# One GAT layer and one gated conv/message layer on 8 cores: new orders of the same calls on four engines, GpSimd's padding memsets right behind its identity

### What is the reference?

```python
    def _L0_gnn_ref(input, adj, W, a):
        ALPHA = 0.2
        NEG = -9000000000000000.0
        F_out = W.shape[1]
        h = input @ W
        a1 = a[:F_out, 0]
        a2 = a[F_out:, 0]
        s = jnp.einsum('bnf,f->bn', h, a1 + a2)
        e = jax.nn.leaky_relu(s, ALPHA)[:, :, None]
        logits = jnp.where(adj > 0, e, NEG)
        att = jax.nn.softmax(logits, axis=2)
        h_prime = jnp.einsum('bij,bjf->bif', att, h)
        return jax.nn.elu(h_prime)
    def _L1_gnn_ref(x, mask, w_se, b_se, conv1_w, bn1_g, bn1_b, bn1_m, bn1_v, conv2_w, bn2_g, bn2_b, bn2_m, bn2_v, w_msg, b_msg, w_ih, b_ih, w_hh, b_hh):
        DIM = 128
        EPS = 1e-05
        def _bn(h, g, b, m, v):
            scale = g / jnp.sqrt(v + EPS)
            return h * scale[None, :, None] + (b - m * scale)[None, :, None]
        def _conv1d(h, w, pad):
            return lax.conv_general_dilated(h, w, window_strides=(1,), padding=[(pad, pad)], dimension_numbers=('NCH', 'OIH', 'NCH'))
        d = x.shape[-1]
        xc = jnp.transpose(x, (0, 2, 1))
        h = _bn(_conv1d(xc, conv1_w, 0), bn1_g, bn1_b, bn1_m, bn1_v)
        h = jax.nn.relu(h)
        h = _bn(_conv1d(h, conv2_w, 8), bn2_g, bn2_b, bn2_m, bn2_v)
        x_conv = jnp.transpose(jax.nn.relu(h + xc), (0, 2, 1))
        s = x @ w_se.T + b_se
        sq = jnp.sum(s * s, axis=-1)
        dist = sq[:, :, None] + sq[:, None, :] - 2.0 * jnp.einsum('bnd,bmd->bnm', s, s)
        A = jnp.exp(-dist) * mask
        msg = jax.nn.relu(x @ w_msg.T + b_msg)
        x_nmp = jnp.einsum('bnm,bmd->bnd', A, msg)
        x_in = jnp.concatenate([x_conv, x_nmp], axis=-1)
        gi = x_in @ w_ih.T + b_ih
        gh = x @ w_hh.T + b_hh
        gi_r, gi_z, gi_n = (gi[..., :d], gi[..., d:2 * d], gi[..., 2 * d:])
        gh_r, gh_z, gh_n = (gh[..., :d], gh[..., d:2 * d], gh[..., 2 * d:])
        r = jax.nn.sigmoid(gi_r + gh_r)
        z = jax.nn.sigmoid(gi_z + gh_z)
        nn_ = jnp.tanh(gi_n + r * gh_n)
        return (1.0 - z) * nn_ + z * x
    h = jnp.maximum(_layernorm(x, axis=-1), 0.0)
    x = x + _L0_gnn_ref(h, adj, L0_gnn_W, L0_gnn_a)
    h = jnp.maximum(_layernorm(x, axis=-1), 0.0)
    x = x + _L1_gnn_ref(h, adj, L1_gnn_w_se, L1_gnn_b_se, L1_gnn_conv1_w, L1_gnn_bn1_g, L1_gnn_bn1_b, L1_gnn_bn1_m, L1_gnn_bn1_v, L1_gnn_conv2_w, L1_gnn_bn2_g, L1_gnn_bn2_b, L1_gnn_bn2_m, L1_gnn_bn2_v, L1_gnn_w_msg, L1_gnn_b_msg, L1_gnn_w_ih, L1_gnn_b_ih, L1_gnn_w_hh, L1_gnn_b_hh)
    return x
```

### What does the change do?

No operation is added or removed; the functions that the calls name are unchanged. GpSimd's pads() moves from behind shifts(2) of the first layer to right behind constants(), vectors() from there to behind the second rstd of the second layer, and ih_rest() to the end. TensorE's 42 spare calls stay 42 in number, with seven more ahead of degrees(0) and none between degrees(0) and degrees(1); its calls of the second layer take a new order. ScalarE's table() moves from the head to near the end, row_counts(0) ahead of front(0). VectorE gets a new order from beginning to end.

```diff
--- before.py
+++ after.py
@@ -434,6 +434,7 @@
                                    ALU.mult).then_inc(kinds_ready, 1)
 
             constants()
+            pads()
             rstd(0, var0, var0_ready, rstd0, rstd0_ready)
             rstd(1, var0, var0_ready, rstd0, rstd0_ready)
             attention_vector()
@@ -441,15 +442,14 @@
             high_weights()
             rstd(2, var0, var0_ready, rstd0, rstd0_ready)
             shifts(2, mv0, rstd0, rstd0_ready, shift0, shift0_ready)
-            pads()
-            vectors()
             rstd(0, var1, var1_ready, rstd1, rstd1_ready)
             row_kinds(1)
             hh_rest()
             rstd(1, var1, var1_ready, rstd1, rstd1_ready)
-            ih_rest()
+            vectors()
             rstd(2, var1, var1_ready, rstd1, rstd1_ready)
             shifts(2, mv1, rstd1, rstd1_ready, shift1, shift1_ready)
+            ih_rest()
 
         @block.tensor
         def _(pe):
@@ -693,9 +693,14 @@
             spare(1)
             spare(1)
             spare(1)
+            spare(1)
+            spare(1)
+            spare(1)
+            spare(1)
+            spare(1)
+            spare(1)
+            spare(1)
             degrees(0)
-            spare(1)
-            spare(1)
             degrees(1)
             spare(1)
             spare(1)
@@ -710,42 +715,37 @@
             project(0)
             project(1)
             tap_sum(4)
-            spare(1)
-            spare(1)
             tap_sum(5)
-            spare(1)
-            spare(1)
-            spare(1)
-            spare(1)
             tap_sum(6)
-            spare(1)
             tap_sum(7)
             spare(1)
-            spare(1)
-            spare(1)
-            spare(1)
-            spare(1)
-            spare(1)
-            spare(1)
             degrees(2)
             spare(1)
             spare(1)
             spare(1)
             spare(1)
             spare(1)
+            spare(1)
+            spare(1)
+            spare(1)
             degrees(3)
+            spare(1)
+            spare(1)
+            spare(1)
+            spare(1)
+            spare(1)
             spare(1)
             spare(1)
             neighbours(2)
             spare(1)
             hidden_state(0)
             project(2)
+            hidden_state(1)
             messages(0)
-            hidden_state(1)
-            residual(0)
             conv1(0)
             conv1(1)
             messages(1)
+            residual(0)
             hidden(0, 0)
             common_high(0, 0, 1)
             common_high(0, 1, 2)
@@ -756,110 +756,110 @@
             common_high(0, 6, 7)
             common_high(0, 7, 8)
             common_high(0, 8, 9)
-            conv2_parts(0, 9, 10)
-            conv2_parts(0, 10, 11)
             common_low(0, 0, 1)
-            conv2_parts(0, 11, 12)
             common_low(0, 1, 2)
             common_low(0, 2, 3)
             common_low(0, 3, 4)
             common_low(0, 4, 5)
+            conv2_parts(0, 9, 10)
+            conv2_parts(0, 10, 11)
+            conv2_parts(0, 11, 12)
             conv2_parts(0, 12, 13)
-            common_low(0, 5, 6)
             conv2_parts(0, 13, 14)
             conv2_parts(0, 14, 15)
             conv2_parts(0, 15, 16)
-            common_low(0, 6, 7)
+            common_low(0, 5, 6)
             conv2_parts(0, 16, 17)
             features(0)
-            common_low(0, 7, 8)
-            common_low(0, 8, 9)
+            hidden_state(2)
+            common_low(0, 6, 7)
             conv2_parts(0, 17, 18)
-            hidden_state(2)
             conv2_parts(0, 18, 19)
             conv2_parts(0, 19, 20)
             conv2_parts(0, 20, 21)
+            conv2_parts(0, 21, 22)
+            common_low(0, 7, 8)
+            common_low(0, 8, 9)
             distances(0)
-            conv2_parts(0, 21, 22)
             conv2_parts(0, 22, 23)
+            conv1(2)
             conv2_parts(0, 23, 24)
+            hidden(0, 1)
+            messages(2)
+            hidden(0, 2)
             conv2_parts(0, 24, 25)
-            messages(2)
+            common_high(1, 0, 1)
+            conv2_parts(0, 25, 26)
             messages(3)
-            conv2_parts(0, 25, 26)
-            conv1(2)
-            hidden(0, 2)
+            common_high(1, 1, 2)
             aggregate(0)
-            aggregate(1)
-            common_high(1, 0, 1)
-            common_high(1, 1, 2)
             common_high(1, 2, 3)
             common_high(1, 3, 4)
+            conv2_parts(1, 9, 10)
+            aggregate(1)
+            conv2_parts(1, 10, 11)
+            conv2_parts(1, 11, 12)
+            conv2_parts(1, 12, 13)
+            common_high(1, 4, 5)
+            common_high(1, 5, 6)
+            nmp_gate(0, 0)
             features(1)
-            common_high(1, 4, 5)
-            nmp_gate(0, 0)
-            conv_gate_high(0, 0)
-            conv_gate_low(0, 0)
-            conv_gate_high(1, 0)
-            common_high(1, 5, 6)
-            conv_gate_low(1, 0)
+            nmp_gate(0, 2)
             common_high(1, 6, 7)
             common_high(1, 7, 8)
+            conv2_parts(1, 13, 14)
+            conv2_parts(1, 14, 15)
             distances(1)
-            nmp_gate(0, 2)
+            conv2_parts(1, 15, 16)
+            conv2_parts(1, 16, 17)
+            conv_gate_high(0, 2)
+            conv_gate_high(0, 0)
             common_high(1, 8, 9)
-            conv2_parts(1, 9, 10)
-            conv_gate_high(0, 2)
-            conv2_parts(1, 10, 11)
+            common_low(1, 0, 1)
+            conv2_parts(1, 17, 18)
+            conv2_parts(1, 18, 19)
+            conv_gate_low(0, 0)
+            common_low(1, 1, 2)
+            common_low(1, 2, 3)
+            conv_gate_high(1, 0)
+            nmp_gate(0, 1)
+            common_low(1, 3, 4)
+            conv_gate_high(0, 1)
+            common_low(1, 4, 5)
+            conv_gate_low(0, 1)
+            conv_gate_low(1, 0)
             conv_gate_low(0, 2)
             conv_gate_high(1, 2)
-            common_low(1, 0, 1)
-            conv_gate_low(1, 2)
-            conv2_parts(1, 11, 12)
-            common_low(1, 1, 2)
-            conv2_parts(1, 12, 13)
-            common_low(1, 2, 3)
-            conv2_parts(1, 13, 14)
-            common_low(1, 3, 4)
-            conv2_parts(1, 14, 15)
-            common_low(1, 4, 5)
-            aggregate(2)
-            aggregate(3)
             common_low(1, 5, 6)
-            conv2_parts(1, 15, 16)
+            conv2_parts(1, 19, 20)
             common_low(1, 6, 7)
             common_low(1, 7, 8)
-            common_low(1, 8, 9)
-            hidden(0, 1)
-            conv2_parts(1, 16, 17)
-            nmp_gate(0, 1)
-            conv_gate_high(0, 1)
-            conv2_parts(1, 17, 18)
-            conv_gate_low(0, 1)
+            conv_gate_low(1, 2)
+            conv2_parts(1, 20, 21)
             conv_gate_high(1, 1)
-            conv_gate_low(1, 1)
-            conv2_parts(1, 18, 19)
-            residual(1)
-            conv2_parts(1, 19, 20)
-            conv2_parts(1, 20, 21)
             conv2_parts(1, 21, 22)
             conv2_parts(1, 22, 23)
             conv2_parts(1, 23, 24)
+            conv_gate_low(1, 1)
+            common_low(1, 8, 9)
             conv2_parts(1, 24, 25)
+            aggregate(2)
+            aggregate(3)
             conv2_parts(1, 25, 26)
+            hidden(1, 2)
+            residual(1)
             hidden(1, 0)
-            nmp_gate(1, 0)
-            hidden(1, 2)
-            conv_gate_high(2, 0)
-            conv_gate_low(2, 0)
-            conv_gate_high(3, 0)
             hidden(1, 1)
-            conv_gate_low(3, 0)
             nmp_gate(1, 1)
             conv_gate_high(2, 1)
             conv_gate_low(2, 1)
             conv_gate_high(3, 1)
             conv_gate_low(3, 1)
+            nmp_gate(1, 0)
+            conv_gate_high(2, 0)
+            conv_gate_low(2, 0)
+            conv_gate_high(3, 0)
+            conv_gate_low(3, 0)
             nmp_gate(1, 2)
             conv_gate_high(2, 2)
             conv_gate_low(2, 2)
@@ -1044,83 +1044,83 @@
 
 
             loads()
-            table()
+            row_counts(0)
             front(0)
-            row_counts(0)
             front(1)
             row_counts(1)
             attention_weights()
             w1_weights()
+            weights(0)
             sums_out(0)
             sums_out(1)
-            weights(0)
             conv2_high(0)
             far_part(0)
             far_part(1)
             elu(0)
+            hh_weights()
+            conv2_high(1)
+            elu(1)
             normalise(2, x_sb, rstd0, shift0, shift0_ready, n0, n0_ready[2])
-            conv2_high(1)
-            hh_weights()
-            elu(1)
+            row_counts(2)
             conv2_high(2)
-            row_counts(2)
             front(2)
+            row_counts(3)
             conv2_high(3)
-            row_counts(3)
+            conv2_high(4)
             ih_weights()
```

(146 more changed lines are left out.)

### Where does the old version spend its time?

The page is one execution under the profiler, slowest core; times in us unless marked ns, Lnnn a source line. Parts: engine busy times, 40 slices in busy tenths (PEclk is TensorE's granted clock), DMA queues, the critical chain, the costliest instruction groups (busy, mean ns, idle before and its releaser), DMA issues.

```text
span 74.5 us, 1824 instructions; the slowest of 8 cores (73.6 to 74.5 us)
## 1 busy us (share of the span) xinstructions
PE 65.5 (88%) x479; PEld 61.6 (83%) x479; DVE 52.9 (71%) x188; ACT 43.3 (58%) x103; POOL 15.8 (21%) x43
## 2 busy tenths in 40 slices
PE   0999999999899988899999999999999999999000
PEld 0999999999799866699999989879998999887000
DVE  1068546899999779998937999879907169608950
ACT  0612244467989878946899679997317150574400
POOL 3008237068988900025000000000000000000000
PEclk9999999999999999999999999999999999999995
DMA  0798998960000588000000000000000002200012
GB/s 0 216 218 260 298 303 288 179 182 12 0 4 4 77 82 167 4 0 0 0 0 0 0 0 0 9 0 0 0 0 0 9 4 70 70 4 0 0 43 97
DMA packets 2890, 4.85 MB, mean 65 GB/s; under 512 B 320, under 2 KB 1728, under 8 KB 2880
## 3 DMA queue, kind: packets, MB, share of 16 engines
q1 hardware_dynamic: 1872, 3.03, 13.4%
q0 software_dynamic: 576, 1.18, 9.3%
q10 hardware_dynamic: 432, 0.53, 2.6%
HBM read 4.21 MB, written 0.52 MB: 64 GB/s over the span
## 4 chain that ended last, share of the span: by engine, by line
PE 70%; DVE 9%; issue 8%; ACT 5%; DVEq 1%; ACTq 1%; POOL 1%; POOLq 0%
PE bank L465 13%; PE bank L458 9%; PE bank L459 8%; PE bank L460 8%; PE bank L605 3%; PE bank L614 3%; PE bank L606 3%; PE bank L494 2%; PE bank L526 2%; PE bank L563 2%; PE bank L669 2%; PE bank L644 2%; PE bank L687 2%; PE bank L680 2%; PE bank L672 2%
## 5 line engine op out<-in xcount | busy, mean ns | idle before, releaser
L465 PE MATMUL bank<-ident 128*128 128x128 f32 x84 | 14.2, 325 | 2.0 <-POOL ident L363 2.0
L465 PEld LDWEIGHTS bank<-ident 128*128 128x128 f32 x84 | 12.9, 236 | 1.9 <-issue 1.9
L458 PE MATMUL bank<-diffH,w2H 128*128 128x256 f32 x34 | 10.0, 294 | 0.0
L459 PE MATMUL bank<-diffH,w2L 128*128 128x256 f32 x34 | 9.6, 283 | 0.0
L460 PE MATMUL bank<-diffL,w2H 128*128 128x256 f32 x34 | 9.6, 283 | 0.0
L417 POOL TENSOR_TENSOR rstd<-var,minus_half 128x2 f32<-128x2 f32 (+1 forms) x6 | 5.7, 949 | 13.5 <-DVE var L1164 13.5
L458 PEld LDWEIGHTS bank<-diffH,w2H 128*128 128x128 f32 x34 | 6.4, 189 | 0.2
L459 PEld LDWEIGHTS bank<-diffH,w2L 128*128 128x128 f32 x34 | 6.4, 190 | 0.0
L460 PEld LDWEIGHTS bank<-diffL,w2H 128*128 128x128 f32 x34 | 6.4, 189 | 0.0
L605 PE MATMUL bank<-oddH,w2H 128*128 128x256 f32 x18 | 4.8, 292 | 0.4 <-ACT oddH L872 0.4
L606 PE MATMUL bank<-oddH,w2L 128*128 128x256 f32 x18 | 4.6, 283 | 0.0
(11 more groups left out here) (172 smaller groups left out, 199.8 us busy)
## 6 DMA issues: line engine op xcount, KB each, us to landing
adjT_sb<-adjT SPq DMA_DIRECT2D x3, 256.0 KB, 10.5
w_raw<-conv SPq DMA_DIRECT2D x1, 576.0 KB, 10.4
w_raw<-conv SPq DMA_DIRECT2D x1, 512.0 KB, 8.6
out<-c SPq DMA_DIRECT2D x4, 128.0 KB, 2.0
ihH<-ih POOLq DMA_DIRECT2D x1, 384.0 KB, 5.5
ihL<-ih POOLq DMA_DIRECT2D x1, 384.0 KB, 5.5
adjT_sb<-adjT ACTq DMA_DIRECT2D x1, 256.0 KB, 5.2
x_sb<-tokens SPq DMA_DIRECT2D x1, 256.0 KB, 9.5
```

The lines of the kernel that those rows point to most:

```text
L458: pe.matmul(result, wH, mH, start=start, stop=False, skip_group_check=shared)
L459: pe.matmul(result, wL, mH, start=False, stop=False, skip_group_check=shared)
L465: pe.matmul(P_hT[0][:, 0:128], ident[:, :], ident[:, :], start=True, stop=True)
```

### What were the times without the change?

| | us |
|---|---|
| median of 3 runs | 76.27 (76.11 to 78.01) |
| profiled execution, its own time | 76.02 |
| its span (slowest of 8 cores; 73.6 to 74.5) | 74.5 |
| TensorE busy | 65.5 (88%) |
| VectorE busy | 52.9 (71%) |
| ScalarE busy | 43.3 (58%) |
| GpSimd busy | 15.8 (21%) |

### Did it help?

Slower: a run takes 2.6% more time than it did.

| | before | after |
|---|---|---|
| median, us | 76.19 (76.09 to 78.01) | 78.19 (77.92 to 78.40) |
| runs | 4 | 4 |
| span of the profiled execution, us | 74.5 | 76.4 |
| ratio to before | | 1.0256, 95% interval 1.0208 to 1.0304 |

What follows compares the result with a forecast made beforehand. The prediction took TensorE to bound the kernel from about 30 us, its start hanging on a chain through wa and VectorE. Sum: 76.3 + 1.1 - 0.4 + 0.35 - 0.25 = 77.1 us; predicted 77.2 us, range 75.6 to 78.6.

Steps and rivals of the forecast that it cites:

- TensorE's dense stretch: TensorE from about 30 us to 68.7 us, busy in every slice: can lose by a new wait but hardly gain.
- the likeliest case: Whole kernel: the sum of 77.1 us, without a late table load; within 2% had chance 0.57.
- the strongest way to a slower time: ScalarE's 1.28 us table load starts only after row_counts(0)'s wait for the degrees: wa about 1 us later still, 78.2 us.
- The spare calls: TensorE's head: five more net ahead of attention_weights, 0.22 us each, so wa comes 1.1 us later.
- both fit before wa: ScalarE's head: with row_counts(0) ahead of front(0), front(0) waits for the degrees too, yet both finish before wa.
- The spare calls taken out further on: TensorE ahead of neighbours(2): five spare calls fewer give little back, as VectorE sets that stretch.
- The terms that give back: Second x1 normalisation: earlier variance(1) removes the 0.29 us wait for GpSimd's rstd, with w1_weights' 0.1 us; 0.4 us gained.
- attended(2) and grown(2) standing ahead of the second hTL: VectorE's middle: both calls ahead of hidden_low(1) lose about 0.35 us.
- The tail: Kernel's end: update gate before reset gate, so VectorE has its kept products done when the last matmul ends; 0.25 us gained.
- pads() early saved nothing: GpSimd: it had slack, so moving pads() early saves nothing.
- vectors() was in time: GpSimd, second layer: the moved vectors(), 3 us, still ends before conv1_out.

### Why was the prediction right in direction and 1.0 us short?

**The main cause: the head of the kernel, in two halves.** VectorE's scores, and what follows from them, wait for the attention vector wa, and the first operation that reads it (sdot) started 1.97 us later (12.76 against 10.79 us). The one half is ScalarE's table load of 1.28 us. It used to run at 2.53 us beside the loads; with the small exponential moved away and the copy of the degrees (the neighbour counts that TensorE sums) as ScalarE's first activation, it ran at 10.20 us, behind the wait for the degrees. With the exponential back at the head, and nothing else, the time fell from 78.19 to 77.17 us. The other half is seven spare matmul calls more ahead of the degrees (two fewer behind them, so five more ahead of wa). With those seven left out as well it fell to 76.22 us, ratio to the kernel before 1.0007 (0.9983 to 1.0032). So these two account for the whole loss.

The other new orders are not without effect; they cancel. In that last kernel, against the kernel before, the first use of wa came 0.19 us earlier (10.60 against 10.79 us; it has two spare calls fewer ahead of wa), the stage to the second x1 normalisation took 0.54 us less, the stage to the last conv1 matmul 0.68 us more, TensorE's dense stretch 0.69 us more, and the tail 0.64 us less. A kernel with exactly five spare calls taken out ahead of wa, and the rest of the new order kept, was not run.

**The step that failed: the load was kept out of the likeliest case.** The prediction summed 77.1 us from the spare calls and small terms, gave the largest chance (0.57) to a time within 2%, and named the load only as the strongest way to a slower time: if it starts only after the wait for the degrees, 78.2 us. It did, the kernel was 2.6% slower, and 78.19 us was measured. One row of the kernel before could not decide it, since there the load had nothing left to wait for (ones_raw, which its activation reads, had been set at 1.14 us, and the row ended on "issue"); the step should have had a larger chance than the third that it got with everything else. The Trainium skill, page "ScalarE: Activation LUTs", section "Step-by-step: what each stage is for", has the compiler place the load right before the activation that needs it; the trace after agrees, and in it the load of 1.28 us stands behind that activation's semaphore wait.

That 78.2 and 78.19 us agree so closely is in part luck. The delay at wa was as forecast for that case (about 2.1 us; 1.97 measured), but the terms behind it were each off by 0.3 to 0.8 us and made up for one another, as the next paragraphs show.

**The spare calls: right in mechanism, a little small.** The prediction took 0.22 us each and five net, 1.1 us at wa. With the load back at the head, so that only the spare calls were left to hold wa, its first use came at 12.04 us, 1.25 us later than in the kernel before. The prediction had also said that the degrees and the high halves h0H, which ScalarE now does in this order, "both fit before wa". With the load at the head that held: VectorE waited for h0H and then another 0.30 us for wa. In the changed kernel, with the load behind the wait, it did not: VectorE waited 3.22 us for h0H and then had wa at once, so there all seven calls counted, and not only the net five.

**The spare calls taken out further on were not worth little.** The prediction said that the five fewer ahead of neighbours(2) give little back. With TensorE's early list put back whole and the exponential at the head, the first use of wa came at 10.89 us, 1.15 us earlier than with the exponential alone, and yet the kernel took 78.05 instead of 77.17 us. ScalarE's new order asks for the tap sums early, and with spare calls between them it waited 1.71 us there.

**The terms that give back: right in sign, larger, and then not paid out.** The prediction gave 0.4 us for the second normalisation of x1 (the input of the second layer) no longer waiting for GpSimd. From the first use of wa to that operation the stage shrank by 1.00 us (14.51 to 13.51 us). This belongs to the new orders only together with the moved spare calls: with TensorE's old early list the same stage took 15.08 us. But then the stage to the last conv1 matmul grew by 0.69 us (3.00 to 3.69), where 0.35 us was taken for attended(2) and grown(2) standing ahead of the second hTL.

**TensorE's dense stretch was not neutral.** The prediction said that it can lose by a new wait, and its sum had nothing for it. From the first matmul with oddH (the odd positions of the first convolution's result, with which the 17-tap convolution begins) to the last matmul it took 38.94 us instead of 38.16. Most of the 0.78 us lies around the transpose of the normalised unit 2 (graphs 2 and 3). Before and after:

```profile
33.10 1.03 POOL L417 TENSOR_TENSOR rstd<-var,minus_half 128x4 f32<-128x4 f32 x1 [7.03 <-DVE var L1164]
34.86 1.65 ACT L895 ACTIVATE n<-x,shift,rstd 128x128 f32<-128x128 f32 x4 [0.52 <-POOL shift L425]
36.40 0.38 PE L635 MATMUL bank<-ident,feat 128*128 128x128 f32 x2
36.54 0.48 PE L614 MATMUL bank<-oddL,w2H 128*128 128x256 f32 x2
```

```profile
33.13 1.98 POOL L417 TENSOR_TENSOR rstd<-var,minus_half 128x4 f32<-128x4 f32 x1 [4.21 <-DVE var L1164]
36.45 1.65 ACT L895 ACTIVATE n<-x,shift,rstd 128x128 f32<-128x128 f32 x4 [0.83 <-POOL shift L425]
37.92 0.38 PE L635 MATMUL bank<-ident,feat 128*128 128x128 f32 x2
38.55 0.63 PE L526 MATMUL bank<-ident,n 128*128 128x128 f32 x4 [0.25 <-issue]
```

After, 0.63 us pass from the features' matmuls (L635) to the transpose behind them; before, the operation behind those matmuls followed after 0.14 us, and the transpose at 37.22 us ran without a wait. That is 0.49 of the 0.78 us; the profile shows 0.25 of it as idle time and names no engine. But in all six kernels with the new orders the transpose started 0.36 to 0.45 us after ScalarE's normalisation of unit 2 had ended (after: 38.10 and 38.55 us). That unit 2 now limits the stretch is also shown by the run in which three calls of the middle were put back: the first matmul with oddH came 0.66 us earlier, TensorE waited 0.52 us at this transpose, and the time stayed at 77.16 us.

What made unit 2 late shows in the trace: ScalarE's normalisation began 1.59 us later, and GpSimd's part before it, from the start of its rstd to the end of the shift, took 3.22 us (33.13 to 36.35) instead of 1.67 (33.10 to 34.77). Which of the moved calls slows GpSimd there was not run and stays open.

**The tail: right in sign.** From the last matmul to the last result 0.16 us went away, where 0.25 was forecast; from there to the end of the span another 0.41 us, which was not foreseen. **pads() early saved nothing, and vectors() was in time**, as said: bnbias ended at 28.93 us and conv1_out began at 30.52 us, released by TensorE.

**In the kernel before, a delay at wa passes through in full.** ScalarE's new head alone, put into it, moved the first use of wa from 10.79 to 11.29 us, and the kernel took 76.59 instead of 76.11 us: 0.50 us in, 0.48 us out. In the changed kernel with the load at the head, the seven spare calls moved it by 1.44 us, and 0.95 us came out.

### What carries over to other kernels?

Look up where the activation table is loaded before ScalarE's first calls are moved: in every kernel here the one load stood at the first activation, a small exponential or a copy, and ran behind that activation's wait, so the first activation should be one that waits for nothing late. Moving warm-up matmuls is moving time: count them as work ahead of whatever stands behind them in the same list, and check which list relies on the place that they left (here ScalarE's new order relied on tap sums without spare calls between them, and took 0.9 us more with them back). When one list is sped up and the end does not move, look for the wait that grew elsewhere before calling the edit useless.

### What did the runs show of the hardware?

The table load ran once in each of the eight traces and took 1283 ns each time, and the activation behind it began 1.29 us after the load's start (10.20 to 11.49 us). In the kernel before with the new head of ScalarE, counts came out 1.36 us later than before (10.03 against 8.67 us), for a wait that ended 0.07 us later. The Trainium skill, page "ScalarE: Activation LUTs", section "What ACT_TABLE_LOAD costs", adds a drain of about 1380 ns to the load for a switch of sets; for this first load, on an idle engine, no such drain shows in the traces.

GpSimd's power on 128x4 elements, 1.03 to 1.05 us elsewhere, took 1.98 us in the second layer of the changed kernel, and 1.98 or 1.99 us in all five other traces with VectorE's new order; the two with the old order have 1.03 us. The timelines of VectorE in those moments, before and after:

```profile
32.84 0.77 DVE L1291 TENSOR_TENSOR ms<-bank,b_ms 128x262 f32<-128x262 f32 x2
33.52 0.69 DVE L1262 TENSOR_TENSOR w2L<-w_raw,w2H 128x512 fp32r<-128x512 f32 x1
```

```profile
32.89 0.69 DVE L1262 TENSOR_TENSOR w2L<-w_raw,w2H 128x512 fp32r<-128x512 f32 x1
33.49 0.72 DVE L1285 TENSOR_TENSOR diffL<-diff,diffH 128x544 fp32r<-128x544 f32 x1
```

Before, the power started at 33.10 us, beside ms, which has one operand in PSUM, and for its last 0.6 us ran beside w2L, which has both operands in SBUF. After, it started at 33.13 us, when w2L was already running, and diffL, also with both operands in SBUF, followed. The Trainium skill, page "SBUF — State Buffer", section "SBUF: two separate sides", says that a VectorE operation with two SBUF inputs and a GpSimd operation that reads SBUF hold a shared port pair against each other. The power's late end after fits that; no run here isolates it.
